# Loads of x on SyncE's queue behind the edges, a third key row in SBUF, node tiles every fourth group of 512 edges, and the signs of the row table early

## The chip, the core and the metric

The kernel runs on one core of a Trainium2 chip (trn2). The metric is the device time of one execution in microseconds (us). Matrix work runs on TensorE (PE; its weight loads are listed as PEld), element work on VectorE (DVE), ScalarE (ACT) and GpSimd (POOL). SyncE (SP), ScalarE and GpSimd each have a queue on which they issue DMAs; SPq and ACTq are such issues in the profile. Each engine goes through its own instructions in order and waits for others by semaphores.

## The reference, cut to what matters

```python
feat = _layernorm(x, axis=-1)                       # 6250 x 256
mean, var = jnp.mean(feat, axis=0), jnp.var(feat, axis=0)
h = (feat - mean) * jax.lax.rsqrt(var + EPS) * gamma + beta
feat_in, feat_out = h @ W_in + b_in, h @ W_out + b_out
a_in = jax.ops.segment_sum(feat_in[src] * iw[:, None], dst, num_segments=N)      # 200000 edges
a_out = jax.ops.segment_sum(feat_out[dst] * ow[:, None], src, num_segments=N)
...                                                  # gates from a_in, a_out, h; blend; x = x + h
...                                                  # layernorm, top-k nodes through an FFN, x = x + y
```

dst is sorted, src is random.

## The kernel before, in words

The 200000 edges become a dense table in DRAM (edge_table). Its rows are blocks of edges with close destinations, its columns are sources, and each cell holds two weights. Then the sums over edges are matrix products. The kernel has three phases.

The first phase runs over 392 windows of 512 edges (the "key groups", NW = 392). For window w:

- PE spreads the window's 512 keys over all partitions (`spread_keys`, L1298, into bank 6 or 7).
- ACT copies them to SBUF (`keep_keys`, L682, into `key_b[w % 2]`).
- DVE compares them with the keys of 128 edges at a time, in four instructions (`compare`, L983, into `same_M[w % 2]`).
- PE sums the weights of equal keys with 16 matmuls of six or seven columns (`repeat_sums`, L1310). They follow the next window's spread in PE's order.
- Every eighth window DVE finishes eight windows (`finish`, L991 to L994), and POOL scatters their cells into the table, four indirect DMAs a window (L581).

In the same phase the work on nodes is put between the windows (`node_steps` on PE and DVE, the loop at the end of ACT's block): statistics of x (w 24 to 40), normalising (44 to 56) and its column sums on PE, centring (62), squares and their sums (63 to 80), scaling of the first group of seven tiles (90). From w = NODE_AT = 92 on, the 49 tiles of 128 nodes follow, one in two windows. In an even window PE transposes a tile of h (L1318, L1319) and ACT copies it; in an odd window PE multiplies it by both weight matrices (L1326, L1327), and ACT stores two rows of results in DRAM (L705, L708). DVE adds the bias at the next even window (L1048), and scales the next group of seven tiles once in seven (`scale_shift`, L999 and L1001). At w = 196 to 247 ACT finds the signs for the row table (L742, one a window), and around w = 252 DVE and PE make the table's bases of them. At w = 292 DVE clears the buffer of h.

SP clears the 40 row blocks of the table (`clear`, L433, 6.27 MB of zeros each). From block 8 on block s waits until s groups of eight windows are finished. ACT's queue first issues the loads of the edges, then those of the parameters, then three of x and one store of zeros (L664 to L667).

The second phase (13 groups of four row blocks, 25 chunks each) loads the table back and multiplies it on PE (L1421, L1429, L1441). It begins when the first is done, and SP can issue its loads only behind its 40 clears. The third phase is the gates and the FFN.

Of the kernel before, what the change touches and what calls it, by code (L numbers as in the profile page):

```python
# [5 lines left out]
P = 128  # L6
# [3 lines left out]
def gnn_ffn(nc, x, src, dst, iw, ow, gamma, beta, w_in, b_in, w_out, b_out, w_x2i, b_x2i, w_h2h,  # L10
# [4 lines left out]
    NODES, D = x.shape  # L15
# [16 lines left out]
    WC = 4  # L32
# [38 lines left out]
    with ExitStack() as ctx:  # L71
# [45 lines left out]

        first = Cut(work, WORK, WORDS_FIXED)
        same_M = [first.take(U * WE // 2).bitcast(bf16).rearrange("p (u n) -> p u n", u=U) for _ in range(2)]
        key_b = [first.take(WE) for _ in range(2)]  # L120
        w_io = first.take(2 * 2 * D).rearrange("p (k n) -> p k n", k=2)
        b_in_b = first.take(D)
        gamma_b = first.take(D)
# [284 lines left out]
        PREP_AT = {0: 0, 8: 1, 12: 2, 16: 3}  # L408
        STATS_AT, AGGR_AT, RSTD_AT, XHAT_AT, SUM_AT = 24, 40, 42, 44, 46
        CENTER_AT, SQ_AT, VAR_AT, CVAR_AT, SCALE_AT = 62, 63, 64, 88, 90  # L410
        NODE_AT = 92
        SIGN_AT = NODE_AT + 2 * NB + 6
        BASE_AT = SIGN_AT + SLOTS + 4
        CLEAR_AIN_AT = BASE_AT + 40
        assert CLEAR_AIN_AT < NW
        ZERO_FIRST = 8

# [7 lines left out]
        def _(sp):  # L425
# [7 lines left out]
                sp.dma_start(ring_rows[s * P:(s + 1) * P, :].rearrange("p (b n) -> p b n", n=ZW),  # L433
                             zeros).then_inc(zero_in[s % 4], 16)

            for s in range(RING):
                if s >= ZERO_FIRST:
                    sp.wait_ge(final, s)
                clear(s)
# [201 lines left out]
        def _(act):  # L641
# [23 lines left out]
            act.dma_start(node_h[:, XH:NB - 1, :], whole[:, XH:NB - 1, :]).then_inc(x_in[1], 16)  # L665
            act.dma_start(node_h[0:LAST, NB - 1, :], x[(NB - 1) * P:NODES, :]).then_inc(x_in[1], 16)
            act.dma_start(fo_table[NPAD:NPAD + P, :], zero[:, 0:D]).then_inc(fo_pad_saved, 16)  # L667
# [9 lines left out]

            def keep_keys(w):
                act.wait_ge(key_row, w + 1)
                if w >= 2:  # L680
                    act.wait_ge(m_done, w - 1)
                nc.scalar.activation(key_b[w % 2], banks[6 + w % 2][:, :], ACT.Copy).then_inc(key_sb, 1)  # L682

            def transposed(t):
                act.wait_ge(hT_psum, t + 1)
                if t >= HB:
                    act.wait_ge(feat_psum, t - HB + 1)
                    act.wait_ge(node_saved[t % HB], 32 * (t // HB))
                nc.scalar.activation(hT[t % HB], banks[t % 2][:, 0:D].rearrange("p (k n) -> p k n", k=2),
                                     ACT.Copy).then_inc(hT_ready, 1)  # L690
# [19 lines left out]
            for w in range(NW):  # L710
                if w in PREP_AT:
                    prepared(PREP_AT[w])
                keep_keys(w)
                if w == AGGR_AT:
                    act.wait_ge(var_ready, 1)
                    nc.scalar.activation(rstd, rstd, ACT.Sqrt).then_inc(std_ready, 1)
                for t in range(NB):
                    if t % 2 and w == XHAT_AT + t // 4:
                        act.wait_ge(shift_ready, 1)
                        nc.scalar.activation(node_h[:, t, :], node_h[:, t, :], ACT.Identity, bias=shift[:, t:t + 1],  # L720
                                             scale=rstd[:, t:t + 1]).then_inc(xhat_act, 1)
# [8 lines left out]
                at = w - NODE_AT  # L730
                if at % 2 == 0 and 0 <= at // 2 < NB:
                    transposed(at // 2)
                if at % 2 == 0 and 0 <= at // 2 - 1 < NB:
                    f_out_rows(at // 2 - 1)
                if at % 2 == 1 and 0 <= at // 2 - 1 < NB:
                    store_node(at // 2 - 1)
                for k in range(SLOTS):
                    if w == SIGN_AT + k:
                        act.wait_ge(rows_b, 1)
                        if k >= 2:  # L740
                            act.wait_ge(row_signs, k - 1)
                        nc.scalar.activation(junk[k % 2][:, 0:NW - 1], banks[0][:, 1:NW], ACT.Sign, bias=row_half[:, k:k + 1],  # L742
                                             scale=-1.0, accum_out=row_w[:, k:k + 1]).then_inc(row_signs, 1)

            act.wait_ge(windows_done, 2)
# [74 lines left out]
        def _(v):  # L820
# [156 lines left out]
            def compare(w):  # L977
                v.wait_ge(key_sb, w + 1)
                if w >= 2:
                    v.wait_ge(totals, w - 1)  # L980
                for u in range(U):
                    t = w * U + u
                    ins = nc.vector.tensor_scalar(same_M[w % 2][:, u, :], key_b[w % 2], key_c[:, t:t + 1], None, ALU.is_equal)  # L983
                ins.then_inc(m_done, 1)

            def finish(o):
# [16 lines left out]
            def node_steps(w):  # L1003
# [33 lines left out]
                if w == SCALE_AT:  # L1037
# [6 lines left out]
                at = w - NODE_AT  # L1044
                if at % 2 == 0 and 0 <= at // 2 - 1 < NB:
                    t = at // 2 - 1
# [8 lines left out]
                    nc.vector.tensor_copy(base_i[0:1, :], row_dst[0:1, :]).then_inc(rowdst_ready, 1)  # L1055
                if w == BASE_AT + 3:
                    v.wait_ge(base_b, 1)
                    nc.vector.tensor_tensor(rel, row_dst, banks[1][:, 0:SLOTS], ALU.subtract).then_inc(base_ready, 1)
# [207 lines left out]
        def _(pe):  # L1266
# [62 lines left out]
            def node_steps(w):  # L1329
# [20 lines left out]
                at = w - NODE_AT  # L1350
                if 0 <= at // 2 < NB:
                    if at % 2 == 0:
                        h_transposes(at // 2)
                    else:
                        features(at // 2)
                if w == SIGN_AT - 1:
                    pe.wait_ge(hT_ready, NB)
                    mm(banks[0][:, :], ones, diag.rearrange("p c n -> p (c n)"), start=True, stop=True).then_inc(rows_b, 1)
                if w == BASE_AT + 1:
                    pe.wait_ge(rowdst_ready, 1)  # L1360
                    mm(banks[1][:, 0:SLOTS], ident[:, 0:1].to_broadcast([P, P]), row_dst, start=True, stop=True).then_inc(base_b, 1)

            pe.wait_ge(needg_ready, 1)
            for w in range(NW):
# [189 lines left out]
```

## Time and profile before

| | |
|---|---|
| median of 3 runs | 4355.14 us (4344.32 to 4356.34) |
| the profiled execution | 4351.96 us, its span 4350.2 us |
| mean granted clock of PE | 0.894 |
| busy share of the span | PE 87%, DVE 31%, ACT 18%, POOL 42% |
| first phase | about 0 to 1103 us |
| second phase | about 1103 to 3762 us |
| third phase | the rest |

The profile describes one execution. Its times run from the start of its span. "Busy" is the time in which an engine worked, the clock is the share of full speed granted to PE. Instructions that have nothing to wait for stand close together in the timeline; where one stands apart, the brackets behind it give the idle time and what ended it.

### The profile page before, as it was taken

To read this page: it belongs to the slowest core of one execution; us is meant where nothing else is said; L and a number is where in the kernel's file an instruction comes from. 1 tells how busy PE (TensorE), PEld (TensorE's weight loads), DVE (VectorE), ACT (ScalarE), POOL (GpSimd) and SP (SyncE) were. 2 spreads that over 40 slices of the span, in tenths; PEclk is the share of its full clock that TensorE was granted. 3 is DMA by queue.
4 is the path that set the end of the run, shared out by engine and by line. 5 is a ranking of instruction groups with operands and counts; after the bars stand their busy time and mean duration, and the time that the engine had idled before them with its cause. 6 is when DMAs were issued, how large, how long until landed. Compare 5 with 4: busy or idle time off the path is not lost.

```text
span 4350.2 us, 55759 instructions
## 1 busy us (share of the span) xinstructions
PE 3763.7 (87%) x21986; PEld 2903.8 (67%) x21986; DVE 1340.2 (31%) x3116; ACT 767.7 (18%) x1515; POOL 1844.9 (42%) x1794
## 2 busy tenths in 40 slices
PE   1357766555899999999999999999999999899598
PEld 0234333222788888888888888888888888644356
DVE  3797667999101011010101010101011010155611
ACT  0133223523111111111111111111111111111011
POOL 1587777787777777777770000000000000033132
PEclk7567776555899999999999999999999999999789
DMA  9609889995439495944445334434343433333111
GB/s 346 227 2 320 301 294 313 340 330 182 137 122 361 153 358 170 325 127 136 127 137 123 129 127 130 131 121 140 127 132 124 132 128 128 116 109 109 45 40 20
DMA packets 515326, 752.87 MB, mean 173 GB/s; under 512 B 63563, under 2 KB 351809, under 8 KB 515065
## 3 DMA queue, kind: packets, MB, share of 16 engines
q1 hardware_dynamic: 367276, 621.16, 43.2%
q10 hardware_dynamic: 92620, 119.95, 8.0%
q0 software_dynamic: 55168, 8.19, 1.9%
q8 instruction: 174, 2.85, 0.3%
q14 instruction: 88, 0.71, 0.0%
HBM read 378.16 MB, written 371.01 MB: 172 GB/s over the span
## 4 chain that ended last, share of the span: by engine, by line
PE 74%; DVE 12%; issue 7%; POOL 2%; ACT 2%; ACTq 1%; DMA 1%; SPq 0%; DVEq 0%; POOLq 0%
PE bank L1429 27%; PE bank L1441 25%; DVE work L983 8%; PE bank L1421 7%; PE bank L1513 2%; PE bank L1310 2%; PE bank L1531 2%; ACT work L682 2%; PE bank L1327 2%; PE bank L1326 2%; PE bank L1298 1%; POOL fin L599 1%; POOL fin L607 1%; DMA work<-edge_table 1%; ACTq L665 1%
## 5 line engine op out<-in xcount | busy, mean ns | idle before, releaser
L581 POOL DMA_INDIRECT edge_table<-payload,index x1568 | 1665.0, 1062 | 578.8 <-issue 475.1
L1429 PE MATMUL bank<-work 128*128 128x256 f32 (+1 forms) x5200 | 1224.2, 386 | 0.0
L1441 PE MATMUL bank<-fin,work 128*128 128x256 f32 x5096 | 1152.1, 379 | 0.0
L1429 PEld LDWEIGHTS bank<-work 128*128 128x128 f32 x5200 | 948.1, 190 | 178.2
L1441 PEld LDWEIGHTS bank<-fin,work 128*128 128x128 f32 x5096 | 965.0, 190 | 146.5 <-issue 6.2
L1119 DVE TENSOR_TENSOR aout<-aout,bank 128x512 f32<-128x512 f32 x300 | 203.0, 677 | 2147.0 <-PE bank L1429 2147.0
L773 ACT ACTIVATE work<-bank 128x512 f32<-128x512 f32 x637 | 346.8, 596 | 2167.4 <-PE bank L1421 2160.4
L983 DVE TENSOR_SCALAR work<-work,aout 128x512 bf16<-128x512 f32 x1568 | 647.3, 483 | 60.5 <-ACT work L682 59.8
L585 POOL MEMSET fin<- 128x2 f32 x1 | 0.1, 101 | 1469.6 <-DVE work L1129 1469.6
L1310 PEld LDWEIGHTS bank<-aout,work 128*128 128x128 bf16 x6272 | 200.7, 103 | 556.4 <-DVE work L983 513.8
L1310 PE MATMUL bank<-aout,work 128*128 128x6 bf16 (+1 forms) x6272 | 227.2, 168 | 350.1 <-DVE work L983 349.8
L1421 PEld LDWEIGHTS bank<-work 128*128 128x128 f32 x2548 | 352.8, 205 | 18.4 <-DMA work<-edge_table 5.6
L1421 PE MATMUL bank<-work 128*128 128x128 f32 x2548 | 353.9, 282 | 4.4 <-DMA work<-edge_table 4.4
L682 ACT ACTIVATE work<-bank 128x512 f32<-128x512 f32 x392 | 234.8, 599 | 619.2 <-PE bank L1298 617.2
L1298 PE MATMUL bank<-aout 128*128 128x512 f16 x392 | 210.0, 536 | 67.2 <-DVE aout L975 67.2
L599 POOL TENSOR_TENSOR fin<-fin 128x512 f32<-128x512 f32 (+1 forms) x25 | 42.8, 1711 | 162.7 <-ACT fin L803 162.7
L1298 PEld LDWEIGHTS bank<-aout 128*128 128x128 f16 x392 | 42.9, 110 | 93.8 <-DVE aout L975 68.7
L1466 PE MATMUL bank<-payload,fin 128*128 128x512 f32 x196 | 93.8, 601 | 0.0
L636 POOL DMA_INDIRECT out_dram<-work,fin x25 | 38.8, 1553 | 128.4 <-DVE work L1263 74.3
L1468 PE MATMUL bank<-payload,ain 128*128 128x512 f32 x196 | 92.1, 592 | 0.0
L1470 PE MATMUL bank<-payload,aout 128*128 128x512 f32 x196 | 92.1, 592 | 0.0
L1513 PE MATMUL bank<-ain,work 128*128 128x512 f32 (+1 forms) x224 | 90.6, 561 | 0.8 <-DVE ain L1247 0.8
(233 smaller groups left out, 1841.8 us busy)
## 6 DMA issues: line engine op xcount, KB each, us to landing
work<-edge_table SPq DMA_DIRECT2D x312, 1024.0 KB
edge_table<-work SPq DMA_DIRECT2D x40, 6272.0 KB
edge_table<-work ACTq DMA_DIRECT2D x3, 25088.0 KB, 109.8
edge_table<-payload,index POOLq DMA_INDIRECT x1568
work<-feat_out_table SPq DMA_DIRECT2D x52, 128.0 KB
work<-edge_table SPq DMA_DIRECT2D x13, 512.0 KB
feat_out_table<-work ACTq DMA_DIRECT2D x50, 128.0 KB, 17.0
h_table<-ain ACTq DMA_DIRECT2D x7, 896.0 KB, 12.6
```

The source lines that it names most:

```text
L581: pool.indirect_dma_start(table, bass.IndirectOffsetOnAxis(index[:, t:t + 1], 0), payload[:, t, :], None).then_inc(landed[w % 2][u], 16)
L682: nc.scalar.activation(key_b[w % 2], banks[6 + w % 2][:, :], ACT.Copy).then_inc(key_sb, 1)
L773: nc.scalar.activation(t_iw[g % 2], banks[g % 2][:, :], ACT.Copy).then_inc(tt_ready, 1)
L983: ins = nc.vector.tensor_scalar(same_M[w % 2][:, u, :], key_b[w % 2], key_c[:, t:t + 1], None, ALU.is_equal)
L1119: nc.vector.tensor_tensor(a, a, b, ALU.add).then_inc(aout_added, 1)
L1298: mm(banks[6 + w % 2][:, :], pick_key[:, w % HW:w % HW + 1].to_broadcast([P, P]), key16[:, w // HW, :], start=True, stop=True).then_inc(ke ...
L1310: ins = mm(banks[4 + o % 2][:, at:at + n], same_M[w % 2][:, u, P * x2:P * (x2 + 1)], pieces_1[:, w * U + u, 0:n], start=u == 0, stop=u == ...
L1421: ins = tr(banks[(g + b) % 2][:, i * P:(i + 1) * P], t[:, i, b * P:(b + 1) * P, 0], ident)
L1429: ins = mm(banks[2 + k % 2][:, f * D:f * D + nb * P], f_rows[:, i, f * P:(f + 1) * P], t[:, i, 0:nb * P, 1], start=i == 0, stop=i == SG - 1)
L1441: ins = mm(banks[4 + i // 2][:, i % 2 * D:(i % 2 + 1) * D], t_iw[(g + b) % 2][:, i * P:(i + 1) * P], f_in[:, ch * CB + b, :], start=False, ...
L1466: mm(z, hT_t[s][:, i, k * P:(k + 1) * P], wh[:, k, :], start=False, stop=False)
L1513: ins = mm(banks[4 + k % 2][:, 0:n * P], w1_s[:, kk, c * P:(c + 1) * P], picked_T[:, 4 * g:4 * g + n, kk * P:(kk + 1) * P], start=kk == 0, ...
```

## The change

It has four parts.

- SP waits until the edges have landed before its first clear. After clear 0 it waits for `x_pad` (DVE's clearing of the last tile of node_h) and issues the three loads of x and the store of zeros that stood on ACT's queue; clears 1 to 39 follow.
- `key_b` has three buffers in place of two, and `keep_keys` waits for an older comparison.
- A node tile takes four windows: transposes in the first, features in the third, ACT's stores in the next tile's second. The 49 tiles end at w = 288 where they ended at 190. The clearing of h's buffer goes from w = 292 to 318.
- The signs are at w = 26 to 77 (before: 196 to 247), the bases at 82 to 85 (before: 252 to 255), in banks 2 and 3.

```diff
-        key_b = [first.take(WE) for _ in range(2)]
+        KB = 3
+        key_b = [first.take(WE) for _ in range(KB)]
...
-        NODE_AT = 92
-        SIGN_AT = NODE_AT + 2 * NB + 6
+        NODE_AT, NODE_EVERY = 92, 4
+        SIGN_AT = 26
         BASE_AT = SIGN_AT + SLOTS + 4
-        CLEAR_AIN_AT = BASE_AT + 40
+        CLEAR_AIN_AT = NODE_AT + NODE_EVERY * NB + 30
...
-            for s in range(RING):
+            sp.wait_ge(edges_in, 16 * 15)
+            clear(0)
+            sp.wait_ge(x_pad, 1)
+            whole = x[0:(NB - 1) * P, :].rearrange("(t p) d -> p t d", p=P)
+            sp.dma_start(node_h[:, 0:XH, :], whole[:, 0:XH, :]).then_inc(x_in[0], 16)
+            sp.dma_start(node_h[:, XH:NB - 1, :], whole[:, XH:NB - 1, :]).then_inc(x_in[1], 16)
+            sp.dma_start(node_h[0:LAST, NB - 1, :], x[(NB - 1) * P:NODES, :]).then_inc(x_in[1], 16)
+            sp.dma_start(fo_table[NPAD:NPAD + P, :], zero[:, 0:D]).then_inc(fo_pad_saved, 16)
+            for s in range(1, RING):
...
-            act.wait_ge(x_pad, 1)
-            whole = x[0:(NB - 1) * P, :].rearrange("(t p) d -> p t d", p=P)
-            act.dma_start(node_h[:, 0:XH, :], whole[:, 0:XH, :]).then_inc(x_in[0], 16)
...
                 act.wait_ge(key_row, w + 1)
-                if w >= 2:
-                    act.wait_ge(m_done, w - 1)
-                nc.scalar.activation(key_b[w % 2], banks[6 + w % 2][:, :], ACT.Copy).then_inc(key_sb, 1)
+                if w >= KB:
+                    act.wait_ge(m_done, w - KB + 1)
+                nc.scalar.activation(key_b[w % KB], banks[6 + w % 2][:, :], ACT.Copy).then_inc(key_sb, 1)
...
+                t, step = (w - NODE_AT) // NODE_EVERY, (w - NODE_AT) % NODE_EVERY
+                if 0 <= t < NB and step == 0:
+                    h_transposes(t)
+                if 0 <= t < NB and step == 2:
+                    features(t)
                 if w == SIGN_AT - 1:
-                    pe.wait_ge(hT_ready, NB)
-                    mm(banks[0][:, :], ones, diag.rearrange("p c n -> p (c n)"), start=True, stop=True).then_inc(rows_b, 1)
+                    pe.wait_ge(prep_act, 3 * WC)
+                    mm(banks[2][:, :], ones, diag.rearrange("p c n -> p (c n)"), start=True, stop=True).then_inc(rows_b, 1)
```

The order on ACT at the start, before, where the loads of x (ain) stand ahead of the first copies of the windows' data (payload):

```order
L660 DMA work<-beta_dram 128x256
L664 DMA ain<-x_dram 128x28x256
L665 DMA ain<-x_dram 128x20x256
L666 DMA ain<-x_dram 106x256
L667 DMA feat_out_table<-work 128x256
L674 ACT_TABLE_LOAD
L674 ACTIVATE aout<-bank 128x4x128
L674 ACTIVATE payload<-bank 128x4x128 x2
```

The same place of SP after the change, where edge_table<-work is a clear:

```order
L425 UNCONDITIONAL_BRANCH
L434 DMA edge_table<-work 4096x1x392
L441 DMA ain<-x_dram 128x28x256
L442 DMA ain<-x_dram 128x20x256
L443 DMA ain<-x_dram 106x256
L444 DMA feat_out_table<-work 128x256
L434 DMA edge_table<-work 4096x1x392 x39
```

Four DMAs have moved from ACT to SP, behind one clear; ACT goes from L669 (beta, the old L660) straight to the table load.

The order on DVE in the stretch of node tiles, after the change (L985 is the comparison, four a window, L1049 the bias, L1001 and L1003 `scale_shift`, L993 to L996 `finish`):

```order
L1049 TENSOR_TENSOR fin<-bank,work 128x256
L1001 TENSOR_TENSOR ain<-ain,work 128x1792
L1003 TENSOR_TENSOR ain<-ain,work 128x1792
L985 TENSOR_SCALAR work<-work,aout 128x512 x16
L1049 TENSOR_TENSOR fin<-bank,work 128x256
L985 TENSOR_SCALAR work<-work,aout 128x512 x8
L993 COPY work<-bank 128x8x3
L995 COPY_PREDICATED index<-work,aout 128x32
L996 TENSOR_REDUCE payload<-bank 128x64
L985 TENSOR_SCALAR work<-work,aout 128x512 x8
```

Sixteen comparisons now lie between two biases, where eight lay before; the scaling still stands behind a bias and ahead of a comparison.

## Rows read from the trace of the kernel before

**Rows 1.** Windows: busy us (x instructions) of PE, PEld, DVE, ACT, POOL; clock; DMA share; GB/s.

```profile
800.00:900.00 100.00, 58.20 (x952) 29.91 (x950) 95.67 (x250) 41.61 (x86) 79.75 (x67) 0.50 1.02 338
...
1200.00:1300.00 100.00, 100.00 (x499) 86.92 (x498) 8.30 (x12) 13.52 (x25) 76.23 (x79) 1.00 0.40 126
```

**Rows 2.** Page, costliest groups: the table's first use on PE.

```profile
L1421 PE MATMUL bank<-work 128*128 128x128 f32 x2548 | 353.9, 282 | 4.4 <-DMA work<-edge_table 4.4
```

**Rows 3.** Timeline of SP's queue: start, duration, line, transfer.

```profile
1000.34 20.09 SPq L433 DMA_DIRECT2D edge_table<-work  x1
1098.00 3.76 SPq L456 DMA_DIRECT2D work<-feat_out_table  x4
```

**Rows 4.** Timeline of the start, in order of time.

```profile
19.52 0.84 ACTq L652 DMA_DIRECT2D fin<-dst_dram  x1
...
26.34 0.17 DVE L832 TENSOR_TENSOR fin<-fin 128x4 f32<-128x4 int32 x1 [26.34 <-DMA fin<-dst_dram]
...
50.91 3.65 PE L1292 MATMUL bank<-work,fin 128*128 128x128 f32 x16 [10.84 <-DVE fin L960]
...
77.52 5.82 ACTq L667 DMA_DIRECT2D feat_out_table<-work  x1
...
84.67 1.07 ACT L674 ACTIVATE aout<-bank 128x512 f32<-128x512 f32 x1
```

**Rows 5.** Timeline of SP's queue, third phase: an issue.

```profile
3759.64 0.48 SPq L482 DMA_DIRECT2D index<-b_x2i_dram  x1
```

**Rows 6.** Timeline, windows without node work: the comparisons.

```profile
852.09 3.26 DVE L983 TENSOR_SCALAR work<-work,aout 128x512 bf16<-128x512 f32 x8 [0.18 <-ACT work L682]
...
855.52 3.26 DVE L983 TENSOR_SCALAR work<-work,aout 128x512 bf16<-128x512 f32 x8 [0.17 <-ACT work L682]
```

**Rows 7.** Timeline, one node tile at 603 us.

```profile
603.49 0.56 PE L1310 MATMUL bank<-aout,work 128*128 128x6 bf16 x16 [1.53 <-DVE work L983]
...
603.90 2.00 PE L1326 MATMUL bank<-work 128*128 128x512 f32 x2
...
607.39 0.38 PE L1298 MATMUL bank<-aout 128*128 128x512 f16 x1
...
607.60 0.42 DVE L1048 TENSOR_TENSOR fin<-bank,work 128x256 f32<-128x256 f32 x1 [2.58 <-PE bank L1327]
...
608.45 3.26 DVE L983 TENSOR_SCALAR work<-work,aout 128x512 bf16<-128x512 f32 x8 [0.42 <-ACT work L682]
...
608.75 0.38 ACT L696 ACTIVATE work<-bank 128x256 f32<-128x256 f32 x1
...
610.17 0.55 PE L1310 MATMUL bank<-aout,work 128*128 128x6 bf16 x16 [1.52 <-DVE work L983]
```

**Rows 8.** PE's busy us and clock in half a microsecond of that tile.

```profile
604.00:604.50 0.50, 0.50 (x3) 0.50 1.04 383
```

**Rows 9.** Timeline, the first node tile's transposes, at the lower clock.

```profile
386.50 0.59 PE L1310 MATMUL bank<-aout,work 128*128 128x6 bf16 x16 [0.55 <-DVE work L983]
...
388.72 1.67 DVE L983 TENSOR_SCALAR work<-work,aout 128x512 bf16<-128x512 f32 x4 [0.42 <-ACT work L682]
```

**Rows 10.** Lines in 400 to 700 us: the scaling of seven tiles.

```profile
L999 DVE TENSOR_TENSOR ain<-ain,work 128x1792 f32<-128x1792 f32 x6 | 12.1, 2016 | 0.0
```

**Rows 11.** Timeline, keys spread for w = 92 and w = 288 (the 93rd and 289th L1298).

```profile
385.37 0.59 PE L1298 MATMUL bank<-aout 128*128 128x512 f16 x1
...
896.83 0.59 PE L1298 MATMUL bank<-aout 128*128 128x512 f16 x1
```

**Rows 12.** Lines up to 1110 us: signs, squares. Timeline: two of ACT's key copies.

```profile
L742 ACT ACTIVATE work<-bank,work 128x391 bf16<-128x391 f32 x52 | 30.3, 584 | 0.0
...
L726 ACT ACTIVATE work<-ain 128x256 f32<-128x256 f32 x49 | 20.1, 414 | 8.3 <-PE bank L1342 7.4 <-DVE ain L1032 0.7
...
330.29 0.60 ACT L682 ACTIVATE work<-bank 128x512 f32<-128x512 f32 x1 [0.17 <-PE bank L1298]
...
332.70 0.60 ACT L682 ACTIVATE work<-bank 128x512 f32<-128x512 f32 x1 [0.17 <-PE bank L1298]
```

More of the change, by code:

```diff
@@ L660, in _ @@
                 act.dma_start(beta_b, beta.partition_broadcast(P)).then_inc(params_in, 16)
-            act.wait_ge(x_pad, 1)
-            whole = x[0:(NB - 1) * P, :].rearrange("(t p) d -> p t d", p=P)
-            act.dma_start(node_h[:, 0:XH, :], whole[:, 0:XH, :]).then_inc(x_in[0], 16)
-            act.dma_start(node_h[:, XH:NB - 1, :], whole[:, XH:NB - 1, :]).then_inc(x_in[1], 16)
-            act.dma_start(node_h[0:LAST, NB - 1, :], x[(NB - 1) * P:NODES, :]).then_inc(x_in[1], 16)
-            act.dma_start(fo_table[NPAD:NPAD + P, :], zero[:, 0:D]).then_inc(fo_pad_saved, 16)
             def prepared(c):
@@ L729, in _ @@
                     nc.scalar.activation(batch_std, batch_std, ACT.Sqrt).then_inc(cstd_ready, 1)
[L730 to L736, printed above, removed]
+                t, step = (w - NODE_AT) // NODE_EVERY, (w - NODE_AT) % NODE_EVERY
+                if step == 0 and 0 <= t < NB:
+                    transposed(t)
+                if step == 0 and 0 <= t - 1 < NB:
+                    f_out_rows(t - 1)
+                if step == 1 and 0 <= t - 1 < NB:
+                    store_node(t - 1)
                 for k in range(SLOTS):
@@ L741, in _ @@
                             act.wait_ge(row_signs, k - 1)
-                        nc.scalar.activation(junk[k % 2][:, 0:NW - 1], banks[0][:, 1:NW], ACT.Sign, bias=row_half[:, k:k + 1],
+                        nc.scalar.activation(junk[k % 2][:, 0:NW - 1], banks[2][:, 1:NW], ACT.Sign, bias=row_half[:, k:k + 1],
                                              scale=-1.0, accum_out=row_w[:, k:k + 1]).then_inc(row_signs, 1)
@@ L982, in compare @@
                     t = w * U + u
-                    ins = nc.vector.tensor_scalar(same_M[w % 2][:, u, :], key_b[w % 2], key_c[:, t:t + 1], None, ALU.is_equal)
+                    ins = nc.vector.tensor_scalar(same_M[w % 2][:, u, :], key_b[w % KB], key_c[:, t:t + 1], None, ALU.is_equal)
                 ins.then_inc(m_done, 1)
@@ L1043, in node_steps @@
                     scale_shift(0)
-                at = w - NODE_AT
-                if at % 2 == 0 and 0 <= at // 2 - 1 < NB:
-                    t = at // 2 - 1
+                t = (w - NODE_AT) // NODE_EVERY - 1
+                if (w - NODE_AT) % NODE_EVERY == 0 and 0 <= t < NB:
                     v.wait_ge(feat_psum, t + 1)
@@ L1057, in node_steps @@
                     v.wait_ge(base_b, 1)
-                    nc.vector.tensor_tensor(rel, row_dst, banks[1][:, 0:SLOTS], ALU.subtract).then_inc(base_ready, 1)
+                    nc.vector.tensor_tensor(rel, row_dst, banks[3][:, 0:SLOTS], ALU.subtract).then_inc(base_ready, 1)
                 if w == CLEAR_AIN_AT:
@@ L1349, in node_steps @@
                     pe.wait_ge(cvar_ready, 1)
[L1350 to L1355, printed above, removed]
+                    pe.wait_ge(row_signs, SLOTS)
+                    pe.wait_ge(base_ready, 1)
+                t, step = (w - NODE_AT) // NODE_EVERY, (w - NODE_AT) % NODE_EVERY
+                if 0 <= t < NB and step == 0:
+                    h_transposes(t)
+                if 0 <= t < NB and step == 2:
+                    features(t)
                 if w == SIGN_AT - 1:
-                    pe.wait_ge(hT_ready, NB)
-                    mm(banks[0][:, :], ones, diag.rearrange("p c n -> p (c n)"), start=True, stop=True).then_inc(rows_b, 1)
+                    pe.wait_ge(prep_act, 3 * WC)
+                    mm(banks[2][:, :], ones, diag.rearrange("p c n -> p (c n)"), start=True, stop=True).then_inc(rows_b, 1)
                 if w == BASE_AT + 1:
                     pe.wait_ge(rowdst_ready, 1)
-                    mm(banks[1][:, 0:SLOTS], ident[:, 0:1].to_broadcast([P, P]), row_dst, start=True, stop=True).then_inc(base_b, 1)
+                    mm(banks[3][:, 0:SLOTS], ident[:, 0:1].to_broadcast([P, P]), row_dst, start=True, stop=True).then_inc(base_b, 1)
             pe.wait_ge(needg_ready, 1)
```

## Prediction

> **What bounds the kernel now.** I read the windows first, to see which engine is full in which phase. In the second phase PE is busy all the time at full clock, and in the first it is DVE that is nearly full, with PE a bit over half busy at half clock [rows 1]. Then the costliest groups, for what the second phase waits for: the first use of the table costs PE 4.4 us in all [rows 2]. So the second phase is PE's own work, none of which the change touches, and it shifts as a whole with its beginning. Then SP's queue, for what opens it: the last clear is issued by 1020 us, while the first load of the second phase is issued at 1098 [rows 3]. The windows open it, not the clears. The clears are free by some 50 to 75 us, which holds as long as the windows do not gain that much; in the change the clears wait for the same groups of windows, so they come forward or go back with them. What the change is worth is the shift of the last window, and I go through the first phase in four stretches.
>
> **Start.** The timeline shows three waits in a row. The edges are there when DVE starts at 26.34, though ACT issued the last of their loads at 19.52. PE has the first prepared columns in PSUM at 50.91 + 3.65 = 54.6. ACT takes them only at 84.67, because its queue sits in the issue of the x loads until 77.52 + 5.82 = 83.3 [rows 4]. After the change ACT has none of the four. It takes the columns at about 54.7, so 30.0 us are won; 28.7 if the table load, which takes the 1.28 us before 84.67, isn't done in the idle time before. The loads of x now stand on SP behind one clear. At the 338 GB/s of a full DMA stretch [rows 1] the clear's 6.27 MB take 18.6 us and the 6.4 MB of x some 19. They start at about 15 to 26 us, so x has landed by 65, and its first reader is w = 24, at 203 us before. That part costs nothing, with some 100 us of cover.
>
> The edges come earlier too. ACT's 15 issues beside SP's clears end at 20.4 [rows 4], having begun at 3, so over 1 us each; an issue with little beside it took 0.48 [rows 5]. Without the clears 15 of them would take some 7 us, and the 3.1 MB of edges some 9 us at 338 GB/s, from 3 us on. I take landing at 15 us, 11 us earlier. Bounds: 0, if issues cost what they did, and 13. Start: -30 - 11 = -41 (-29 to -43).
>
> **Windows 0 to 92.** Only the signs are new here, one a window from w = 26 on: 0.58 us on ACT [rows 12], and some 0.2 for reading its accumulator. They matter where ACT has no gap. Windows with squares are such: key copies start 2.41 us apart, and ACT is idle 0.17 before one [rows 12]. ACT's own work there becomes 0.60 + 1.24 (three squares of 0.41) + 0.79 = 2.63, so about 0.25 more in each of 14 windows, 3.5 us; 11 us if the whole 0.79 showed in each. Windows 44 to 57 have a gap nearly as long as a sign, I take 1.5. The row table's matmul and the bases, some 2 us, move here out of a later stretch whose measured length holds them. Sum +7 (+2 to +14).
>
> **The third key row.** It does nothing that I can find. The copy for window w waits for the comparison of w-2 before, of w-3 after. But PE spreads key w only behind `repeat_sums` of w-2, which itself waits for that comparison. So the copy can't be early in either kernel. 0 us, and if it isn't, that is part of the first rival.
>
> **Node tiles, w = 92 to 288.** Before, these 196 windows took 896.83 - 385.37 = 511.5 us [rows 11]: 49 tiles in 98 windows, then 98 windows nearly free of node work. In the second half two windows take 855.52 - 852.09 = 3.43 us, of which DVE works 3.26 [rows 6], and a finish every eighth. In the first half the pair takes 610.17 - 603.49 = 6.68 [rows 7]. There PE does both feature matmuls, and the next key row waits behind them: spread at +3.90, comparison at +4.96. Only one comparison is hidden meanwhile.
>
> Spreading the tile over four windows doesn't remove this stall. The features still stand ahead of a key spread, and still one comparison of 1.63 is hidden by them. I follow the four windows from the L1310 ahead of the features, at 0. The comparison behind the stall starts at 4.96 and ends at 6.59. Now DVE adds the bias, 0.42 [rows 7]. Before, it did that in the stall, for nothing; now the features are two windows old and DVE is the busy engine. Two more comparisons of 1.63 and 0.1 to the next L1310 give 6.59 + 0.42 + 3.26 + 0.1 = 10.4. One thing may come on top: the second of them needs a key spread behind the tile's transposes. In the row at the lower clock that took 388.72 - 386.50 = 2.22 from L1310 to comparison [rows 9], and 0.38 for the copy of f_out ahead of it on ACT [rows 7]; from 6.68 that is 9.3 in place of 8.6, so 11.0 a tile. I take 10.5, near the lower end, since at this place of the tile before, the key's matmul ran 0.38, not the 0.59 of the lower clock [rows 7, 11]: the features had lifted the clock for what follows them. 49 tiles: 514.5 (510 to 539).
>
> The scaling of seven tiles is 2 x 2.02 us on DVE [rows 10], six times in this stretch. Before, much of it lay in DVE's idle time behind the bias. Now it stands between two comparisons of a busy DVE: 24 us. The finish lies behind the window ahead of the features' own and stays hidden. Together 538.5 against 511.5: +27 (+22 to +52).
>
> **The rest**, w = 288 to 391, is as before: plain windows and one clearing of h's buffer. The moved work on SP, POOL and in the DMA queues gives nothing back, as PE fills the second phase.
>
> Sum: -41 + 7 + 27 = -7 against 4352.0, the profiled execution, 4345. The median of three stands 3 us higher; 4348 against it. I say 4347.
>
> **The rivals.**
>
> *Faster: the tiles cost no more than before, or less.* The features run at half clock: 0.50 granted while they run [rows 8]. For a shift of the tile against the moment at which the clock rises, part of them would run at the upper of the two levels, 2.4 in place of 1.2 GHz. Wholly so would save half of 3.49 us [rows 7], 1.7 a tile, 86 us. A quarter of that takes 21 us off: 4326. For it: nothing fixes where in a longer period the rise falls. Against: before, the period of 6.7 held the features at the lower level. It needs only 6 us beyond my sum to be a gain of 0.3%. Chance 0.25.
>
> *Slower: PE falls back to the lower clock between tiles, so that every tile pays the late key.* Place: the spread behind the transposes. Price: 11.0 a tile in place of 10.5, 24 us, total 4371. It decides from 10.9 a tile on, where the total passes 4368. For it: the plain windows run at 0.50 throughout [rows 1], and now half of the tile's period is of that kind. The Trainium skill, TensorE: Matmul & The Clock Gate, part 1 on the HAM clock gate, says that the throttled clock is the default and only activity releases it, and its section on HAM oscillation that bursts with gaps between them pay the release again each time. By that rule a tile in more windows would run more of its work at 1.2 GHz, the 4371 above rather than 4347; the rows agree so far as PE's features themselves start at 0.50 even in the denser stretch. Chance 0.25, of which 0.03 stays within 0.3%.
>
> *The same in two other ways*: the edges land no earlier (-0 in place of -11: 4358), or x on SP comes late and holds the statistics. The second needs x 100 us later than worked out; I give it 0.02 within my forecast. The forecast with these: 0.5, its own range 4334 to 4368.
>
> **How the numbers follow.** Three runs of this kernel lie within 12 us, so 0.3%, 13 us, is about what a measurement can tell from no change: 4342 to 4368. Of my forecast's 0.5, 0.1 lies below 4342 (the start's full gain with signs hidden) and 0.4 within. With the rivals: faster 0.1 + 0.25 = 0.35, same 0.4 + 0.03 = 0.43, slower 0.22. The range leaves out a tenth on each side, within the two rivals: 4322 to 4376. The upper end is the node stretch at its bound of +52 with the rest as summed (4373) and little more.
>
> **What the profile after would show.** ACT's first copy of prepared columns near 44 us, right behind PE, and the first key spread near 55. DVE's first instruction at about 15; at 26 would make the term 0. Key spread of w = 92 near 351 (385 - 41 + 7). Four windows of node tile in 10.5 us; 10.1 or less speaks for the first rival, 11 for the second, and the clock in the windows there says which. The bias (L1049) with no idle time ahead of it. Key spread for w = 288 near 890, the second phase's first load near 1091, and from there on the same 3250 us as before. A second phase that is longer or shorter by more than 5 us, a wait on the clears ahead of it, or a wait for x at w = 24 would make the prediction wrong in a way that I don't expect.

## The result, and the profile after

| | before | after |
|---|---|---|
| median (14 runs each) | 4355.86 us (4344.32 to 4364.73) | 4364.4 us (4361.81 to 4371.29) |
| ratio, 95% interval | | 1.002 (1.0012 to 1.0029) |
| profiled execution: time, span | 4351.96, 4350.2 us | 4361.81, 4360.1 us |
| mean granted clock | 0.894 | 0.889 |

The changed kernel is slower by 0.2%, 8.5 us. That is less than the 0.3% that I had called no change, but the 95% interval of the ratio leaves 1 out, and I had forecast 8 us in the other direction.

Where the time went is read from the starts of key spreads, one for each window. The table holds these starts in us, and the lengths between them. w = 391 is the last window; "rest" is the span less its start.

| | w=0 | w=92 | w=288 | w=391 | 92 to 288 | rest |
|---|---|---|---|---|---|---|
| before | 96.1 | 385.4 | 896.8 | 1092.5 | 511.5 | 3257.7 |
| forecast | 55 | 351 | 890 | | 538.5 | same |
| after | 55.4 | 347.7 | 899.9 | 1096.9 | 552.2 | 3263.2 |

So the start gave 40.7 us, of which 37.7 were left at w = 92. The node tiles then cost 40.7, the last 103 windows 1.3 and the rest 5.6, which makes the 9.9 us between the two spans. The timeline of the start answers to [rows 4]. The first time is the start, the second the duration, and the brackets hold the idle time ahead and what ended it.

```profile
8.87 0.27 ACTq L661 DMA_DIRECT2D fin<-dst_dram  x1
...
15.82 0.17 DVE L834 TENSOR_TENSOR fin<-fin 128x4 f32<-128x4 int32 x1 [15.82 <-DMA fin<-dst_dram]
...
29.08 21.27 SPq L442 DMA_DIRECT2D ain<-x_dram  x1
40.22 3.65 PE L1293 MATMUL bank<-work,fin 128*128 128x128 f32 x16 [10.75 <-DVE fin L962]
43.90 1.07 ACT L676 ACTIVATE aout<-bank 128x512 f32<-128x512 f32 x1 [30.34 <-PE bank L1293]
```

ACT has issued the edges by 9.1, where it took until 20.4. DVE has them at 15.82. ACT takes PE's first columns right behind it. The blocking issue of x is still there, 21.27 us, but on SP, where nothing is late by it.

One node tile answers to [rows 7]. L1311 is `repeat_sums`, L1327 the features, L1299 the key spread, L684 its copy, L985 the comparison, L1049 the bias and L1319 a transpose.

```profile
569.25 0.59 PE L1311 MATMUL bank<-aout,work 128*128 128x6 bf16 x16 [0.97 <-DVE work L985]
...
569.70 2.05 PE L1327 MATMUL bank<-work 128*128 128x512 f32 x2
...
573.10 0.38 PE L1299 MATMUL bank<-aout 128*128 128x512 f16 x1
...
574.15 1.76 DVE L985 TENSOR_SCALAR work<-work,aout 128x512 bf16<-128x512 f32 x4 [2.80 <-ACT work L684]
...
575.83 0.41 DVE L1049 TENSOR_TENSOR fin<-bank,work 128x256 f32<-128x256 f32 x1
...
575.96 0.56 PE L1311 MATMUL bank<-aout,work 128*128 128x6 bf16 x16 [1.87 <-DVE work L985]
...
576.38 0.45 PE L1319 MATMUL bank<-work,ain 128*128 128x128 f32 x1
...
576.84 0.63 PE L1299 MATMUL bank<-aout 128*128 128x512 f16 x1
...
578.27 3.13 DVE L985 TENSOR_SCALAR work<-work,aout 128x512 bf16<-128x512 f32 x7 [0.45 <-ACT work L684]
...
580.00 0.59 PE L1311 MATMUL bank<-aout,work 128*128 128x6 bf16 x16 [1.08 <-DVE work L985]
```

DVE waits twice in a tile. It waits 2.80 us for the key behind the features, and 0.45 for the key behind the transposes, although the bias lies in front of that wait. From the sums ahead of the features to the next comparison it is 4.90 us (the stall), to the next sums 1.81, past the transposes to the next comparison 2.31, and to the last sums 1.73, together 10.75.

This tile is one with a short stall. Over the 42 tiles without a scaling (the last tile left out), the same four steps in the mean, beside what my sum had:

| step | sum of the prediction | mean measured |
|---|---|---|
| sums ahead of the features to the next comparison | 4.96 | 5.13 |
| comparison to sums | 1.72 | 1.80 |
| sums to the comparison behind bias and transposes | 1.96 | 2.19 |
| comparison to sums | 1.73 | 1.75 |
| tile | 10.37, taken as 10.5 | 10.86 |

The kernel before had 4.72 in the mean for the first step (43 tiles without a scaling), between 3.3 and 5.2 us. The row that I forecast from (4.96) lay above that mean.

The windows of PE over the same tile show the clock: bounds in us, length, busy us (instructions), clock, DMA share, GB/s.

```profile
569.00:571.00 2.00, 1.75 (x18) 0.50 0.36 102
571.00:573.00 2.00, 2.00 (x3) 0.52 0.99 355
573.00:575.00 2.00, 1.10 (x19) 1.00 1.02 370
575.00:578.00 3.00, 1.63 (x23) 0.72 1.01 345
578.00:580.00 2.00, 0.92 (x17) 0.50 1.01 337
```

The features run at 0.50, the 1.2 GHz level. The clock is up right behind them, and it is down again by the time of the late key, whose spread takes 0.63 us at 576.84 where the one behind the features took 0.38. The lines of the 196 feature matmuls (busy us, mean ns of one), before in 385 to 897 us, then after in 328 to 900 us:

```profile
L1326 PE MATMUL bank<-work 128*128 128x512 f32 x98 | 82.1, 935 | 0.0
L1327 PE MATMUL bank<-work 128*128 128x512 f32 x98 | 86.5, 983 | 0.0
```

```profile
L1327 PE MATMUL bank<-work 128*128 128x512 f32 x98 | 100.7, 1131 | 0.0
L1328 PE MATMUL bank<-work 128*128 128x512 f32 x98 | 89.5, 1016 | 0.0
```

The same matmuls took 169 us before and 190 after. The whole stretch, with the columns of [rows 1], first before, then after:

```profile
385.40:896.80 511.40, 344.06 (x3633) 168.13 (x3631) 379.25 (x922) 173.73 (x398) 404.16 (x353) 0.66 0.94 313
```

```profile
348.00:900.00 552.00, 368.42 (x3627) 180.24 (x3626) 378.82 (x915) 143.93 (x293) 434.41 (x387) 0.62 0.96 322
```

DVE does the same work, 379 us, in 40 us more. PE needs 24 us more for nearly the same instructions, at a lower mean clock; 22 of the 24 are the features. DVE's waits in the kernel before, in 385 to 897 us (us in total, times, longest), are 131.0 in all:

```profile
DVE fin L1048 <- PE bank L1327: 98.9, 49, 2.7
DVE work L983 <- ACT work L682: 32.1, 80, 2.1
```

After, they are 168.4, 37 more, which is nearly the whole of the longer stretch.

### The profile page after: what moved, and what is told of

Its sections match the earlier page's. It is cut to its first block, busy times and chain, and to the rows that moved or that the text cites. A ratio compares the mean times of both kernels' runs of the same rounds, so it can differ in the third digit from the quotient of the medians.

```text
span 4360.1 us, 55760 instructions
## 1 busy us (share of the span) xinstructions
PE 3789.6 (87%) x21986; PEld 2917.0 (67%) x21986; DVE 1341.9 (31%) x3116; ACT 766.0 (18%) x1515; POOL 1842.2 (42%) x1794
## 3 DMA queue, kind: packets, MB, share of 16 engines
q1 hardware_dynamic: 373704, 627.70, 43.9%
## 4 chain that ended last, share of the span: by engine, by line
PE 71%; issue 8%; DVE 8%; POOL 8%; ACT 2%; DMA 2%; POOLq 0%; ACTq 0%; SPq 0%; DVEq 0%
PE bank L1431 27%; PE bank L1443 25%; PE bank L1423 7%; POOL edge_table L590 6%; DVE work L985 5%; PE bank L1515 2%; PE bank L1533 2%; PE bank L1327 1%; PE bank L1328 1%; PE bank L1311 1%; ACT work L684 1%; POOL fin L608 1%; POOL fin L616 1%; DMA work<-edge_table 1%; PE bank L1407 1%
## 5 line engine op out<-in xcount | busy, mean ns | idle before, releaser
L985 DVE TENSOR_SCALAR work<-work,aout 128x512 bf16<-128x512 f32 x1568 | 657.6, 486 | 203.1 <-ACT work L684 202.1
L1311 PEld LDWEIGHTS bank<-aout,work 128*128 128x128 bf16 x6272 | 202.0, 103 | 577.8 <-DVE work L985 535.9
L1311 PE MATMUL bank<-aout,work 128*128 128x6 bf16 (+1 forms) x6272 | 228.1, 168 | 369.9 <-DVE work L985 369.3
L1423 PEld LDWEIGHTS bank<-work 128*128 128x128 f32 x2548 | 352.8, 205 | 23.8 <-DMA work<-edge_table 10.9
L684 ACT ACTIVATE work<-bank 128x512 f32<-128x512 f32 x392 | 234.8, 599 | 569.4 <-PE bank L1299 547.4
L1299 PE MATMUL bank<-aout 128*128 128x512 f16 x392 | 211.5, 540 | 36.9 <-DVE aout L977 36.9
L1327 PE MATMUL bank<-work 128*128 128x512 f32 x98 | 100.7, 1131 | 0.0
```

Of the source, the lines that this page charges most:

```text
L684: nc.scalar.activation(key_b[w % KB], banks[6 + w % 2][:, :], ACT.Copy).then_inc(key_sb, 1)
L1299: mm(banks[6 + w % 2][:, :], pick_key[:, w % HW:w % HW + 1].to_broadcast([P, P]), key16[:, w // HW, :], start=True, stop=True).then_inc(ke ...
L1311: ins = mm(banks[4 + o % 2][:, at:at + n], same_M[w % 2][:, u, P * x2:P * (x2 + 1)], pieces_1[:, w * U + u, 0:n], start=u == 0, stop=u == ...
L1327: mm(banks[2 + t % 2][:, :], hT[t % HB][:, 0, :], w_io[:, 0, :], start=True, stop=False)
L1423: ins = tr(banks[(g + b) % 2][:, i * P:(i + 1) * P], t[:, i, b * P:(b + 1) * P, 0], ident)
```

## Experiments

### The parts by themselves

`sp_only` has only the first part: the kernel before, with SP waiting for the edges and issuing x behind its first clear.

```diff
-            for s in range(RING):
+            sp.wait_ge(edges_in, 16 * 15)
+            clear(0)
...
+            for s in range(1, RING):
```

> The kernel before with the loads of x on SP behind the edges, and nothing else of the change. Theory (the stretches add up, and the second phase passes a shift on whole): 41 us less, about 4315, with w = 92 spread at 344.5 and the last windows 41 us early. Rival (the second phase begins when the clears or POOL's scatters let it, so an earlier end of the windows is given back): the last windows 41 us early, but the total within 15 us of before.

`every4_only` is the kernel before with only the tiles spread. The signs stay behind the tiles and so come at w = 294 to 345, and h's buffer is cleared at w = 318.

```diff
-        NODE_AT = 92
+        NODE_AT, NODE_EVERY = 92, 4
...
-        CLEAR_AIN_AT = BASE_AT + 40
+        CLEAR_AIN_AT = NODE_AT + NODE_EVERY * NB + 30
```

> The kernel before with a node tile in every four windows, signs after the tiles and the clearing of h's buffer at w = 318; loads of x stay on ACT. Theory (the tiles alone lose the time): w = 92 to 288 take 550 us in place of 511, the total 35 to 45 us more, about 4395. Rival (the tiles cost what I forecast, +27, and the loads on SP or the signs cost the rest of the changed kernel): 4383 or less.

`tiles_every2` is the changed kernel with the old distance of tiles.

```diff
-        NODE_AT, NODE_EVERY = 92, 4
+        NODE_AT, NODE_EVERY = 92, 2
...
-                if 0 <= t < NB and step == 2:
+                if 0 <= t < NB and step == NODE_EVERY // 2:
```

> The changed kernel with a node tile in every two windows again (the clearing of h's buffer at w = 220); loads on SP, third key row and early signs stay. Theory: start -41, signs +3, tiles 0: about 38 us below before, 4318. Rival (early signs cost more than 3 us, or something else in the change loses time): 4330 or more.

| | median us | ratio to before (95%) | w=92 | 92 to 288 | w=391 |
|---|---|---|---|---|---|
| sp_only | 4322.2 | 0.9909 (0.9892 to 0.9925) | 346.0 | 507.1 | 1048.7 |
| every4_only | 4403.55 | 1.0097 (1.0081 to 1.0114) | 387.1 | 553.3 | 1140.0 |
| tiles_every2 | 4322.23 | 0.9905 (0.9889 to 0.9922) | 347.6 | 531.9 | 1061.8 |

The first part gives some 39 us and the spacing of the tiles takes 42. That adds up to 4 us of loss, and 8.5 were measured; each ratio is known to some 7 us, so the parts add up within that. Signs and third key row together show no effect: `tiles_every2` has them and `sp_only` has not, and their medians are equal, which holds within the 16 us over which single executions of `sp_only` lie. (The 531.9 of `tiles_every2` hold the clearing of h's buffer, 10.7 us on DVE, which `sp_only` has later. The other 14 lie in the windows of the tiles, which took 345.5 us where `sp_only` took 330.5 and, in a second execution, 338.7.) The result is therefore a gain and a loss of nearly equal size, and it was above all the loss that was mis-sized.

### What a tile pays for: the bias or the late key?

My sum had the bias, 0.42 us a tile, on the path, and the late key as something that "may come on top". `bias_in_stall` puts the bias back in the idle time behind the features.

```diff
-                t = (w - NODE_AT) // NODE_EVERY - 1
-                if (w - NODE_AT) % NODE_EVERY == 0 and 0 <= t < NB:
+                t = (w - NODE_AT) // NODE_EVERY
+                if (w - NODE_AT) % NODE_EVERY == 3 and 0 <= t < NB:
```

> The changed kernel with DVE's bias, and the scaling behind it, in the window behind the features (fourth of the tile) in place of the next tile's first, so that DVE does them while it has no key row. Theory (what the spread tiles lost is DVE work that came out of the stall): 0.42 x 49 = 20 us and some 3 of 4 us of each of six scalings, 18: 38 us below the changed kernel, about 4326. Rival (the loss is PE's clock: key rows and transposes at the lower clock): 5 us below it at most, about 4360.

Measured: 4362.06 us, ratio 1.0 (0.999 to 1.001); 92 to 288 took 553.6, and 552.2 without the edit. The bias does stand in the stall now:

```profile
573.83 0.42 DVE L1049 TENSOR_TENSOR fin<-bank,work 128x256 f32<-128x256 f32 x1 [1.99 <-PE bank L1328]
...
576.44 0.55 PE L1311 MATMUL bank<-aout,work 128*128 128x6 bf16 x16 [1.81 <-DVE work L985]
...
578.68 3.29 DVE L985 TENSOR_SCALAR work<-work,aout 128x512 bf16<-128x512 f32 x8 [0.72 <-ACT work L684]
```

From L1311 to the comparison it is still 2.24 us. Over the 42 tiles this step is 2.18 in the mean, and 2.19 without the edit. In the tile shown only DVE's wait has grown, from 0.45 to 0.72. The path there is PE's sums, the transposes, the spread and ACT's copies, and the bias had lain beside it. My step was wrong, and so was the expectation of this run.

`all_in_stall` also moves the transposes of the next tile, and ACT's copy of them, behind the features.

```diff
-                if 0 <= t < NB and step == 0:
-                    h_transposes(t)
+                if 0 <= t + 1 < NB and step == 3:
+                    h_transposes(t + 1)
```

> The kernel of the run with the bias behind the features, and also PE's transposes and ACT's copy of them there (the fourth window of the tile before), as they stood when a tile took two windows. Theory (what the spread tile lost is a key that comes late behind the transposes, 2.05 to 2.24 us after L1311 where a comparison takes 1.63; the bias had room in that wait, so moving it alone gave nothing): about 0.55 us a tile, 27 us below that run, 4335, the 196 windows of tiles in 525 to 530. Rival (PE's lower clock slows the whole chain, wherever the transposes are): 4355 or more.

Measured: 4328.6 us, ratio 0.9921 (0.9905 to 0.9938); 92 to 288 took 523.6. The timeline shows a tile with one stall where there were two; sixteen comparisons follow without a gap:

```profile
565.00 0.42 DVE L1049 TENSOR_TENSOR fin<-bank,work 128x256 f32<-128x256 f32 x1 [2.06 <-PE bank L1328]
...
566.06 6.86 DVE L985 TENSOR_SCALAR work<-work,aout 128x512 bf16<-128x512 f32 x16 [0.63 <-ACT work L684]
```

The view of waits over 348 to 900 us adds them up (us in total, times, longest). After:

```profile
DVE work L985 <- ACT work L684: 168.4, 99, 3.8
```

In `bias_in_stall`, 164.8 in all:

```profile
DVE fin L1049 <- PE bank L1328: 101.8, 48, 2.7
DVE work L985 <- ACT work L684: 63.0, 98, 1.7
```

In `all_in_stall`, 141.0:

```profile
DVE fin L1049 <- PE bank L1328: 101.4, 49, 2.7
DVE work L985 <- ACT work L684: 39.6, 71, 1.6
```

The 27 us fewer of waiting are nearly all of the 29 us by which the stretch became shorter. The step behind the transposes fell from 2.19 to 1.47 in the mean, and the stall grew from 5.13 to 5.27. So bias and transposes in this place cost some 0.6 us a tile together. The bias alone gives nothing back. What the transposes alone would give was not run; I estimate 0.3, as the bias of 0.42 would then stand in the path again (1.47 + 0.42 against 2.19). Most of the rest of DVE's waiting is the stall behind the features.

### The stall behind the features

The stall comes from PE's order: the features stand between `repeat_sums` of w-1 and the spread of key w+1, which DVE needs one comparison later. `ahead` puts each spread one place earlier.

```diff
-                spread_keys(w)
+                if w == 0:
+                    spread_keys(0)
+                if w + 1 < NW:
+                    spread_keys(w + 1)
                 if w:
                     repeat_sums(w - 1)
```

> The changed kernel with PE spreading the keys of w+1 before it sums the repeats of w-1 and does window w's node work, so that the next key row doesn't wait behind the features. Theory (the stall behind the features, 3.3 us a tile, is the order on PE): tiles in 8.0 to 8.5 us per four windows instead of 10.8, plain windows in DVE's 1.63 to 1.7 a window instead of 1.71 and more; windows done some 150 us earlier, if the clears on SP let the second phase start then (they end at about 980 in the changed kernel, and their pace is the DMA's); total 4210 to 4250. Rival (the comparison is held by the repeats' matmuls or by DVE, not by the key row): 4330 or more.

`ahead_two_rows` is the same with two key rows in place of three.

```diff
-        KB = 3
+        KB = 2
```

> The same with two key rows. Theory (a copy for w+1 needs the comparison of w-1 done, which leaves 1.63 us for a copy of 0.6, so even here the third row has no work): within 5 us of the run with three rows. Rival (with the spread ahead the third row is what lets the copy run ahead): 20 us or more above it.

`ahead_every2` is `ahead` with tiles in every second window, as in `tiles_every2` (the features' step becomes `NODE_EVERY // 2`, and h's buffer is cleared at w = 220).

```diff
-        NODE_AT, NODE_EVERY = 92, 4
+        NODE_AT, NODE_EVERY = 92, 2
```

> The kernel with the spread ahead, three key rows, and a node tile in every two windows. Theory (with the stall gone, the denser tiles are bound by PE, 3.5 us of features and 2 us of other work for two windows, while tiles in four windows are bound by DVE): the tile and the two plain windows take 5.6 + 3.3 = 8.9 in place of 8.2 us, so the last window is 30 us later than with four; the total is later by that, or by less if the clears open the second phase. Rival (the two spacings cost the same as before the change): no difference in the last window.

| | median us | ratio to before (95%) | w=92 | 92 to 288 | w=391 |
|---|---|---|---|---|---|
| ahead | 4228.18 | 0.9687 (0.967 to 0.9704) | 328.6 | 453.1 | 964.4 |
| ahead_two_rows | 4223.92 | 0.9686 (0.9669 to 0.9702) | 328.1 | 450.1 | 961.0 |
| ahead_every2 | 4210.44 | 0.9657 (0.9639 to 0.9676) | 326.9 | 447.8 | 945.3 |

The order of one small matmul was worth 136 us against the changed kernel, far more than the change itself. In these kernels a spread belongs to an earlier window by construction, so the gain is counted better by the starts of the comparisons: 11 us before w = 92, 108 from there to w = 288, and 12 from there to w = 391. In this tile of `ahead` DVE compares all through the features and the bias follows without a wait:

```profile
499.88 1.11 PE L1327 MATMUL bank<-work 128*128 128x512 f32 x2
499.91 3.25 DVE L985 TENSOR_SCALAR work<-work,aout 128x512 bf16<-128x512 f32 x8
...
503.07 0.41 DVE L1049 TENSOR_TENSOR fin<-bank,work 128x256 f32<-128x256 f32 x1
```

DVE's waits in 348 to 900 us fell from 168.4 to 59.5:

```profile
DVE work L985 <- ACT work L684: 36.2, 77, 1.4
DVE fin L1049 <- PE bank L1328: 23.3, 33, 1.1
```

The third key row still does nothing, even where keys are spread earlier.

`ahead_every2` went against my expectation, which had made the dense tiles the slower ones. It is the fastest of all: 4210.44 (4206.91 to 4218.56), 150 us less than before in the same comparison, and 18 less than `ahead` (4219.4 to 4228.79). Its 447.8 us hold the clearing of h's buffer, which `ahead` has later. I had reckoned with 3.5 us of features a tile, as in [rows 7], and they took 2.5. The lines of the two feature matmuls (busy us, mean ns of one) in `ahead`:

```profile
L1327 PE MATMUL bank<-work 128*128 128x512 f32 x98 | 91.9, 1038 | 0.0
L1328 PE MATMUL bank<-work 128*128 128x512 f32 x98 | 83.7, 955 | 0.0
```

And in `ahead_every2`, with its windows of PE over the 98 windows that hold the tiles:

```profile
L1327 PE MATMUL bank<-work 128*128 128x512 f32 x98 | 62.7, 726 | 0.5 <-ACT work L691 0.5
L1328 PE MATMUL bank<-work 128*128 128x512 f32 x98 | 58.8, 686 | 0.0
```

```profile
326.90:597.70 270.80, 188.97 (x1960) 0.88 1.01 337
```

The same 196 instructions took 54 us less. PE's clock was 0.88 in the mean of the windows with tiles, and 0.73 in those of `ahead`:

```profile
328.60:781.80 453.20, 329.75 (x3635) 172.00 (x3632) 389.33 (x927) 139.36 (x293) 362.76 (x297) 0.73 0.99 332
```

The clears are the next limit. In the changed kernel SP waits 113.3 us for the windows before it can load. In `ahead` this wait is 4.8 us, and in `ahead_every2` it is gone: SP's last wait is for a clear to land. There SP issues the second phase's first load at 957.59 (after: 1102.35), 8.0 us behind the start of the last sums where it is 2.5 in the other two, and PE then waits 9.89 us for the loads:

```profile
963.08 3.33 PE L1397 MATMUL bank<-work 128*128 128x256 f32 x7 [9.89 <-DMA work<-feat_out_table]
```

### The third key row and the signs

`two_key_rows` is the changed kernel with `KB = 2`.

```diff
-        KB = 3
+        KB = 2
```

> The changed kernel with two key rows again. Theory (PE's order, not the key buffer, decides when a key is copied): within 3 us of the changed kernel, 4361 to 4367. Rival (the third row hides part of the stall, and the changed kernel would be slower without it): 4370 or more.

`signs_late` is the changed kernel with the signs behind the tiles, as before.

```diff
-        SIGN_AT = 26
+        SIGN_AT = NODE_AT + NODE_EVERY * NB + 6
```

> The changed kernel with the signs after the tiles (w = 294 to 345) as the kernel before had them, in the plain windows. Theory (early signs cost 3 us where ACT also squares): 0 to 5 us below the changed kernel, w = 92 spread at 344 to 346 in place of 347.7. Rival (the signs, moved, carry the loss that the spread tiles don't explain): 4355 or less.

| | median us | ratio to before (95%) | w=92 | 92 to 288 | w=391 |
|---|---|---|---|---|---|
| two_key_rows | 4362.58 | 1.001 (1.0 to 1.0021) | 349.4 | 553.8 | 1100.4 |
| signs_late | 4360.96 | 1.0008 (0.9999 to 1.0018) | 344.6 | 553.9 | 1098.4 |

The third row does nothing here either, within some 4 us. Moving the signs back brings w = 92 forward by 3.1 us, and by the last window nothing of it is left. The early signs cost 3 us where they stand, and I can't show that they cost or give anything in the end.

### How far one execution can be trusted

In the kernel before, 98 windows with tiles had taken 334.8 us, and in `sp_only` 330.5. I ran `sp_only` twice more.

> The kernel of the first run again, unchanged, for its tile windows: its profiled execution took 4306.8 us with 330.6 us in windows 92 to 190, its three others 4322. Theory (the same instructions take 330 or 345 us in these 98 windows, by how the rises of PE's clock fall on the features): total and tile windows move together, 4307 with 331 or 4322 with 345. Rival (the profiled execution is short somewhere else): tile windows at 331 whatever the total.

> The same once more: two pairs of a total and the length of windows 92 to 190 are needed to see whether they move together. Theory: as in the run before it. Rival: tile windows at 331 whatever the total.

Windows of PE over the same 98 windows (w = 92 to 190) in `sp_only` and `sp_only_b`; in `sp_only_c` they took 332.11, with PE busy 238.42:

```profile
345.98:676.53 330.55, 238.21 (x1967) 0.74 0.89 298
```

```profile
346.27:684.95 338.68, 244.76 (x1966) 0.74 0.88 296
```

The profiled spans were 4305.1, 4315.2 and 4310.6. The same program needs 8 us more in one execution than in another at this one place, with PE busy 6.5 us longer for the same instructions. My expectation had two lengths, 331 and 345, each with its own total; 338.7 is neither, so it was wrong as put. That the tiles are at 331 whatever the total is refuted as well. A single profile measures such a stretch to some 2%. The 49 tiles at distance four vary less: 552.2, 553.3, 553.6, 553.8 and 553.9 in five kernels.

## Why the prediction was wrong, step by step

- **Start: right.** -41 was forecast and -40.7 measured, with DVE's first instruction at 15.8 (forecast 15), ACT's first copy at 43.9 (44), and the first spread at 55.4 (55). x is no part of any wait.
- **Windows 0 to 92: a little high.** +7 was forecast; the gain shrank from 40.7 to 37.7, so +3. `signs_late` gives 3.1 for the signs.
- **Third key row: right**, 0 us in both comparisons.
- **Node tiles: the step that failed.** +27 was forecast and +40.7 measured, inside the bounds of +22 to +52. The term mis-sized is the tile, 10.5 us: it took 10.86 in the mean, 18 us over 49 tiles. The six scalings added about 3.5 each where I had 4.04, which takes 3 off. The four steps in the table above sum to 10.37 in my reckoning. Two of them were too small: the stall, 5.13 for 4.96, and the step past the transposes, 2.19 for 1.96. In the second I put the bias on the path with 0.42 and left the late key out, because the features had lifted the clock. That was wrong twice. The bias alone gives nothing back (`bias_in_stall`), and the late key decides the step. The clock was up at the key's first spread, but in the tile shown the key behind the transposes took 0.63 us on PE, no less than the 0.59 of the lower clock [rows 11]. The stall I read from one tile of the kernel before, and took it as fixed when tiles move apart. But the features became slower, 190 us for 169. Against the kernel before, the stall grew by 0.41 a tile in the mean, which is some 20 of the 40.7 us. That its length goes with the distance is borne out by other kernels: 191 us of features in `every4_only`, and 163 in `sp_only` (172 and 165 in its other executions), though also 179 in `tiles_every2`. The rest is what came out of the stall: bias, transposes and scaling.
- **The second rival**, PE back at the lower clock between tiles, had 11.0 a tile and a chance of 0.25. Its mechanism is the one that the runs show, at two places where it had named one, and not in every tile: the late key took 2.05 us in some and up to 2.34 in others. Its own point of decision was 10.9, and the kernel stands nearly on it. The Trainium skill, TensorE: Matmul & The Clock Gate, part 1, has the slower clock as the default from which only activity releases PE. The trace agrees with it: 0.50, 1.00, 0.72, 0.50 in the tile's windows within 11 us, and 0.62 in the mean of the stretch after, 0.66 before.
- **The first rival** didn't happen here: the features took 2.05 us a pair at L1327 at the clock 0.50. It is what happened in `ahead_every2`.
- **The second phase: not passed on whole.** I had the shift of the last window as the shift of the end. The first load of the second phase is 4.4 us later than before (1102.35 and 1098.00), the end 9.9. 5.6 us more went behind it, nearly all at one place, where I had called more than 5 a sign of being wrong. Part of it can be chance: from the last key spread to the end the fourteen profiled executions took 3256.5 to 3263.2 us, and three of `sp_only` alone lie 3.4 apart. PE in windows of 10 us, after:

```profile
2240.00:2250.00 10.00, 10.00 (x50) 1.00 0.90 26
2250.00:2260.00 10.00, 10.00 (x51) 1.00 0.80 20
2260.00:2270.00 10.00, 1.84 (x9) 0.80 0.82 164
```

Before:

```profile
2300.00:2310.00 10.00, 8.68 (x43) 1.00 0.63 44
2310.00:2320.00 10.00, 7.91 (x39) 1.00 0.72 236
```

PE loses 8.16 us there after and 3.41 before, 4.8 of the 5.6.

The terms together: the forecast had -7 for the profiled execution, and +9.9 came. Of the 17 us between them the tiles' stretch has 13.7, the second phase 5.6 and the last windows 1.3, and the windows up to 92 gave 4 back. So the sign of the result hangs on two small sizes, one of them in a stretch that I had taken as fixed. That -41 and +41 nearly cancel is chance and no property of the kernel.

## What to carry to other kernels

Before you spread long instructions over more of a loop, look at what stands behind them in their engine's order. Here the stall came from the place of the key spread, behind the features. More distance between the tiles did not remove it, and took work out of its shadow. Issue the small instruction that feeds the busy engine ahead of the long one (136 us here). Then try the long ones close together again, which gave another 18 us here. Work that leaves another engine's idle time isn't free just because it is small, but it needn't cost its length either. The chain that runs beside it decides, and one experiment with that piece alone shows it. And read a step that recurs 49 times over many of them: in the kernel before, the stall lay between 3.3 and 5.2 us, and my forecast rested on one tile.

## What the runs showed of the hardware that I had not expected

How much of the features runs at the upper clock differs more between one order of the same work and another than I had allowed. The 196 feature matmuls took 163 to 179 us in the kernels with tiles at distance two (the kernel before, `sp_only`, `tiles_every2`), 190 to 191 at distance four and 195 in `all_in_stall`. With the key spread ahead it was 176 at distance four (`ahead`) and 121 at distance two (`ahead_every2`).

The second is a slow spot of the loads behind POOL's last scatter. The scatters of `ahead_every2` (least, median and longest in ns, first and last start in us), then its windows of PE:

```profile
L590 POOL DMA_INDIRECT edge_table<-payload,index x1568: 963/967/13380, 97.6 to 2412.1; - x196
```

```profile
2420.00:2430.00 10.00, 10.00 (x51) 1.00 0.84 21
```

From 2410 to 2430 us the core's DMA engines are 0.63 to 0.84 busy and move 21 GB/s, where the ten microseconds before had 106. PE loses 2.62 us right behind. In the changed kernel the last scatter starts at 2242.5 and the windows from 2240 show the same; before, it starts at 2288.1. PE lost 2.6 to 8.2 us at it. It followed POOL's end in each of these kernels; what causes it was not tried and stays open, as does why PE loses more of it in one kernel than in another.
